# Loading x and the first weight slices through one DMA queue, with the start-up order rearranged

### Which function is being tuned?

```
xn = layernorm(x)                         # x: 8 x 2048 x 2048, one 2048 x 2048 per core
q, k, v = xn @ wq, xn @ wk, xn @ wv       # 16 heads of 128; rotary embedding on q and k
attn = softmax(causal(q k^T / sqrt(128)))
y = x + (attn v) @ wo + xn @ w_ternary^T + bias
```

### Which lines change?

START is rearranged: the V units of tiles 0 to 3 come before tiles 4 and 5, two more units come before tile 8. The x tiles move from SyncE's queue to GpSimd's, in one order with the first weight slices: tiles 0 to 3, wk, wv, tiles 4 to 7, wq, tiles 8 to 15; the semaphore waits between the two queues go. SyncE keeps the rotary tables (each after a tile of its chunk has landed) and small constants. ScalarE normalizes a tile two items ahead instead of three, and takes the reciprocal deviation of tiles below 8 three items ahead instead of four. VectorE computes a tile's mean term ahead of a unit's rotation instead of behind it.

```
-START = [T0 T1 T2 T3 U0 U1 T4 T5 U2 U3 U4 T6 T7 U5 U6 T8 U7 T9 U8 T10 U9 T11 U10 U11 U12 T12 U13 T13 U14 T14 U15 T15]
-START += [("U", u_) for u_ in range(16, NSTART)]
+START = [T0 T1 T2 T3 U0 U1 U2 U3 T4 T5 U4 T6 T7 U5 U6 U7 U8 T8 U9 T9 U10 T10 U11 T11 U12 U13 T12 U14 T13 U15 T14 U16 T15]
+START += [("U", u_) for u_ in range(17, NSTART)]
...
 # ScalarE
-                    t = start_tile(k + 3)
+                    t = start_tile(k + 2)
                     if t is not None:
                         normalize(t)
+                    t = start_tile(k + 3)
+                    if t is not None and t < 8:
+                        rstd_of(t)
                     t = start_tile(k + 4)
-                    if t is not None:
+                    if t is not None and t >= 8:
                         rstd_of(t)
...
 # VectorE
-                    if k >= 0:
-                        ev, x = START[k]
-                        if ev == "T":
-                            evac_second_half(x)
-                        elif UNITS[x][0] in ("K", "Q"):
-                            rotate(x)
+                    ev, x = START[max(k, 0)]
+                    if k >= 0 and ev == "T":
+                        evac_second_half(x)
                     t = start_tile(k + 3)
                     if t is not None:
                         mean_term(t)
+                    if k >= 0 and ev == "U" and UNITS[x][0] in ("K", "Q"):
+                        rotate(x)
                     t = start_tile(k + 4)
                     if t is not None:
                         stats(t)
...
 # GpSimd
-                load_w(wk, wk_d, 0, dWk)
-                e.wait_ge(dX[0], 32)
-                load_w(wv, wv_d, 0, dWv)
-                e.wait_ge(dX[2], 32)
-                load_w(wq, wq_d, 0, dWq)
+                for t in range(NT):
+                    if t == 4:
+                        load_w(wk, wk_d, 0, dWk)
+                        load_w(wv, wv_d, 0, dWv)
+                    if t == 8:
+                        load_w(wq, wq_d, 0, dWq)
+                    if t >= 4:
+                        e.wait_ge(aN, t - 3)
+                    e.dma_start(out=XS[t % 4][:, :], in_=bass.AP(x_d.tensor, ...)).then_inc(dX[t % 4], 16)
...
 # SyncE
-                for t in range(NT):
-                    if t >= 4:
-                        e.wait_ge(aN, t - 3)
-                    if t == 4:
-                        e.wait_ge(dWk, 16)
-                    if t == 6:
-                        e.wait_ge(dWv, 16)
-                    if t == 8:
-                        e.wait_ge(dWq, 16)
-                    e.dma_start(out=XS[t % 4][:, :], in_=bass.AP(x_d.tensor, ...)).then_inc(dX[t % 4], 16)
-                    if t % 4 == 3:
-                        e.dma_start(out=tab[:, ...], in_=bass.AP(tab_d.tensor, ...)).then_inc(dTab[t // 4], 16)
-                    if t == 3:
-                        for cst, cst_d in ((tri, tri_d), (one, one_d), (onf, onf_d)):
-                            e.dma_start(out=cst[:, :], in_=cst_d).then_inc(dC2, 16)
+                for c in range(CH):
+                    e.wait_ge(dX[1], 16 * (c + 1))
+                    e.dma_start(out=tab[:, ...], in_=bass.AP(tab_d.tensor, ...)).then_inc(dTab[c], 16)
+                for cst, cst_d in ((tri, tri_d), (one, one_d), (onf, onf_d)):
+                    e.dma_start(out=cst[:, :], in_=cst_d).then_inc(dC2, 16)
```

More of the change, by code:

```diff
@@ L140 @@
 IT_Q = END_IT[NPROJ - 1]
-START = [("T", 0), ("T", 1), ("T", 2), ("T", 3), ("U", 0), ("U", 1), ("T", 4), ("T", 5), ("U", 2), ("U", 3), ("U", 4),
-         ("T", 6), ("T", 7), ("U", 5), ("U", 6), ("T", 8), ("U", 7), ("T", 9), ("U", 8), ("T", 10), ("U", 9), ("T", 11),
-         ("U", 10), ("U", 11), ("U", 12), ("T", 12), ("U", 13), ("T", 13), ("U", 14), ("T", 14), ("U", 15), ("T", 15)]
-START += [("U", u_) for u_ in range(16, NSTART)]
+START = [("T", 0), ("T", 1), ("T", 2), ("T", 3), ("U", 0), ("U", 1), ("U", 2), ("U", 3), ("T", 4), ("T", 5), ("U", 4),
+         ("T", 6), ("T", 7), ("U", 5), ("U", 6), ("U", 7), ("U", 8), ("T", 8), ("U", 9), ("T", 9), ("U", 10), ("T", 10),
+         ("U", 11), ("T", 11), ("U", 12), ("U", 13), ("T", 12), ("U", 14), ("T", 13), ("U", 15), ("T", 14), ("U", 16),
+         ("T", 15)]
+START += [("U", u_) for u_ in range(17, NSTART)]
 for k_, (ev_, x_) in enumerate(START):
@@ L789, in add_bias @@
                     e.tensor_tensor(out=XA[a % 4][:, :], in0=XA[a % 4][:, :], in1=BS[cb % 2][:, :], op=ALU.add).then_inc(gB, 1)
-                load_w(wk, wk_d, 0, dWk)
-                e.wait_ge(dX[0], 32)
-                load_w(wv, wv_d, 0, dWv)
-                e.wait_ge(dX[2], 32)
-                load_w(wq, wq_d, 0, dWq)
+                for t in range(NT):
[6 more added lines that the diff above has]
+                        e.wait_ge(aN, t - 3)
+                    e.dma_start(out=XS[t % 4][:, :], in_=bass.AP(x_d.tensor, t * 128 * E, [[E, 128], [1, E]])).then_inc(dX[t % 4], 16)
                 for g in range(1, NP):
@@ L859, in _ @@
                 e.dma_start(out=idn[:, :], in_=idn_d).then_inc(dC, 16)
-                for t in range(NT):
-                    if t >= 4:
-                        e.wait_ge(aN, t - 3)
-                    if t == 4:
-                        e.wait_ge(dWk, 16)
-                    if t == 6:
-                        e.wait_ge(dWv, 16)
-                    if t == 8:
-                        e.wait_ge(dWq, 16)
-                    e.dma_start(out=XS[t % 4][:, :], in_=bass.AP(x_d.tensor, t * 128 * E, [[E, 128], [1, E]])).then_inc(dX[t % 4], 16)
-                    if t % 4 == 3:
-                        e.dma_start(out=tab[:, (t // 4) * 1024:(t // 4 + 1) * 1024],
-                                    in_=bass.AP(tab_d.tensor, (t // 4) * 1024, [[2 * S, 128], [1, 1024]])).then_inc(dTab[t // 4], 16)
-                    if t == 3:
-                        for cst, cst_d in ((tri, tri_d), (one, one_d), (onf, onf_d)):
-                            e.dma_start(out=cst[:, :], in_=cst_d).then_inc(dC2, 16)
+                for c in range(CH):
+                    e.wait_ge(dX[1], 16 * (c + 1))
+                    e.dma_start(out=tab[:, c * 1024:(c + 1) * 1024],
+                                in_=bass.AP(tab_d.tensor, c * 1024, [[2 * S, 128], [1, 1024]])).then_inc(dTab[c], 16)
+                for cst, cst_d in ((tri, tri_d), (one, one_d), (onf, onf_d)):
+                    e.dma_start(out=cst[:, :], in_=cst_d).then_inc(dC2, 16)
                 load_wf(0)
```

### Where does the old version spend its time?

One profiled execution on the slowest core, in us unless ns is written; L12 is line 12 of the kernel. 1 busy time (PEld: TensorE's weight loads), 2 busy tenths in 40 slices (PEclk: granted clock), 3 DMA queues, 4 the chain that ended last, 5 costly groups with the idle time before them and its releaser, 6 DMA issues.

```text
span 1489.5 us, 24473 instructions; the slowest of 8 cores (1476.4 to 1489.5 us)
## 1 busy us (share of the span) xinstructions
PE 1405.7 (94%) x7842; PEld 767.5 (52%) x7986; DVE 764.1 (51%) x1301; ACT 586.7 (39%) x771; POOL 113.4 (8%) x96
## 2 busy tenths in 40 slices
PE   2677999999999999999999999999999999999998
PEld 1444674474475466466457447544444444444444
DVE  3556437736746855986995886774420110110121
ACT  3444366666666555555555555554310000000000
POOL 0000000000000000000000000000011121121132
PEclk9979999999999999999999999999999999999999
DMA  8851723435344224397377566227664353455253
GB/s 209 189 184 33 98 64 93 79 94 113 80 92 101 38 47 72 85 155 150 75 135 146 107 128 128 58 90 180 161 190 144 82 151 113 96 133 118 85 155 128
DMA packets 173562, 170.58 MB, mean 115 GB/s; under 512 B 72448, under 2 KB 138112, under 8 KB 171392
## 3 DMA queue, kind: packets, MB, share of 16 engines
q1 hardware_dynamic: 104848, 113.17, 27.8%
q0 software_dynamic: 57792, 33.56, 17.5%
q10 hardware_dynamic: 10800, 22.29, 4.0%
HBM read 157.45 MB, written 36.70 MB: 130 GB/s over the span
## 4 chain that ended last, share of the span: by engine, by line
PE 80%; DVE 8%; DMA 6%; issue 4%; ACT 1%; DVEq 0%; ACTq 0%; SPq 0%; POOLq 0%
PE pj L350 22%; PE pj L340 14%; PE sc L467 7%; PE sc L450 6%; PE pj L467 4%; PE pv L467 4%; PE pj L330 3%; PE pv L450 3%; PE pj L450 3%; DVE tt L648 2%; PE sc L384 2%; PE pv L408 2%; PE pv L407 2%; PE sc L383 2%; DMA wk_s<-wk 2%
## 5 line engine op out<-in xcount | busy, mean ns | idle before, releaser
L551 ACT ACTIVATE et<-sc,bias 128x1024 bf16<-128x1024 f32 x320 | 315.2, 985 | 252.0 <-PE sc L384 154.2
L340 PE MATMUL pj<-wv_s,xnT 128*128 128x256 bf16 x2048 | 246.8, 274 | 11.9 <-ACT xnT L502 8.9
L350 PE MATMUL pj<-xnT,wk_s 128*128 128x512 bf16 x1000 | 241.1, 381 | 13.0 <-ACT xnT L502 11.9
L350 PE MATMUL pj<-xnT,wq_s 128*128 128x512 bf16 x999 | 242.8, 383 | 1.3 <-issue 0.2
L340 PEld LDWEIGHTS pj<-wv_s,xnT 128*128 128x128 bf16 x2048 | 200.3, 98 | 56.0 <-issue 12.8
L648 DVE TENSOR_TENSOR tt<-rr,tab_s 128x1024 bf16<-128x1024 bf16 x128 | 156.9, 1226 | 13.3
L350 PEld LDWEIGHTS pj<-xnT,wk_s 128*128 128x128 bf16 x1024 | 99.7, 98 | 123.8 <-issue 14.9
L350 PEld LDWEIGHTS pj<-xnT,wq_s 128*128 128x128 bf16 x1024 | 100.3, 99 | 115.1 <-issue 4.1
L668 DVE TENSOR_TENSOR acc<-acc,et 128x1024 f32<-128x1024 f32 x96 | 117.4, 1222 | 48.6 <-ACT et L551 47.5
L734 DVE TENSOR_TENSOR ob<-sc,xa 128x512 f32<-128x512 f32 x32 | 22.1, 692 | 185.1 <-PE sc L467 185.1
L789 POOL TENSOR_TENSOR xa<-xa,bs 128x512 f32<-128x512 f32 x64 | 80.9, 1264 | 358.3 <-DMA xa<-x 237.7
(11 more groups left out here) (97 smaller groups left out, 1518.3 us busy)
## 6 DMA issues: line engine op xcount, KB each, us to landing
wst<-wf SPq DMA_DIRECT2D x64, 512.0 KB, 4.5
xst<-x SPq DMA_DIRECT2D x16, 1024.0 KB, 7.7
xa<-x SPq DMA_DIRECT2D x64, 256.0 KB, 4.1
y<-ob ACTq DMA_DIRECT2D x64, 256.0 KB, 3.9
wk_s<-wk POOLq DMA_DIRECT2D x8, 1024.0 KB, 11.7
wv_s<-wv POOLq DMA_DIRECT2D x8, 1024.0 KB, 10.9
wq_s<-wq POOLq DMA_DIRECT2D x8, 1024.0 KB, 11.6
wtT_scr<-wtT SPq DMA_DIRECT2D x32, 256.0 KB, 3.4
```

The source lines that it names most:

```text
L340: mm = e.matmul(bank[:, (k // 16) * 256:(k // 16 + 1) * 256], cols(xnT, eb * S + tile * 128, 128, NT * S), cols(wv, eb * 256, 256, NT * 25 ...
L350: mm = e.matmul(bank[:, :], cols(w, s * 256 + (a % 2) * 128, 128, NT * 256), cols(xnT, s * S + c * 512, 512, NT * S), start=(s == 0), stop ...
L551: e.activation(out=ET[x % NET][:, 0:n], in_=sc[:, 0:n], func=AF.Exp, scale=INV_SQRT_D, bias=bias3[:, :]).then_inc(aE, 1)
```

### What were the times without the change?

| what | value |
|---|---|
| median of 3 runs | 1490.05 us (1488.75 to 1490.68) |
| profiled execution, its own time | 1491.23 us |
| its span, slowest core | 1489.5 us (cores 1476.4 to 1489.5) |
| PE busy | 1405.7 us (94%) |
| DVE (VectorE) busy | 764.1 us (51%) |
| ACT (ScalarE) busy | 586.7 us (39%) |
| PE busy in 0 to 30, 30 to 60, 60 to 90 us | 7.46, 16.51, 18.83 us |
| PE busy in 90 to 120, 120 to 150, 150 to 180 us | 24.36, 20.94, 28.43 us |
| DMA busy share in 0 to 30, 30 to 60, 60 to 90 us | 0.90, 0.82, 0.80 |
| first matmul of attention | 174.15 us |

### Faster or slower?

The edit saved 0.59% of the run time.

| what | before | after |
|---|---|---|
| median | 1490.34 us (1488.75 to 1490.68, 4 runs) | 1481.2 us (1480.76 to 1481.54, 4 runs) |
| ratio after to before | | 0.9941, 95% interval 0.9923 to 0.9958 |
| profiled execution, its span | 1491.23 us, 1489.5 us | 1480.76 us, 1479.2 us |
| cores, shortest to longest span | 1476.4 to 1489.5 us | 1467.1 to 1479.2 us |
| first matmul of attention, mean of 8 cores | 170.0 us | 160.9 us |

What follows compares the result with a forecast made beforehand. In the first 174 us PE waits for operands, and a PE-bound stream follows, so start-up gains should arrive almost in full. Gains of 11 + 1 + 4 = 16 us give 1474 us, range 1463 to 1485.

Steps and rivals of the forecast that it cites:

- The first unit starts near 31 us instead of 41.9, a gain of 11.: Start-up: with tile 4 taken after two K and two V units, VectorE copies tile 3 at about 29 us; gain 11 us.
- wk's landing: Start-up loads: in one queue behind the undisturbed first four tiles, wk should land at about 27 to 29 us.
- That this gain reaches the end: Behind the start-up: a PE-bound stream, PE busy 94% of the span, so start-up gains should arrive almost in full.
- 1 us net: Tiles 4 to 7: PE's 8.94 us wait and 6.11 us of slow matmuls mostly go, statistics stay behind evacuations; 1 us gained.
- About 0.5 us for each of eight tiles, 4 us: Alternating tiles and units: normalize's 2.90 us wait behind a rotation goes, evacuations wait for statistics; 4 us gained.
- The one queue: Start-up loads: wk shared engines with x tiles, later transfers waited by semaphore; one queue brings wv near 38 us, no hand-over.
- The opposite way: x tiles from GpSimd slower or late, 1 us more on each of 16, later wk: 1493 us; slower by over 0.2%: 0.08.

### Why was the prediction right in direction and too large?

The main cause of the measured gain is the new order of statistics: VectorE computes a tile's mean term, for which ScalarE's normalization waits, ahead of a unit's rotation instead of behind it, and ScalarE normalizes a tile, and takes the deviation of the first eight, one item later. From 75 to 150 us normalization waited 15.2 us for mean terms before, and not at all with the new order. That order alone, on the kernel before, took 1481.46 us, as the whole change does (1481.2); the whole change without it took 1489.09. The mean term ahead of the rotation is its larger half: in the whole change, putting it back alone costs 3.4 us, putting ScalarE's order back alone nothing measurable (1481.13), and both 7.7. The prediction gave this order 4 us of its 16; the rest it put on parts that together bring nothing on top. That 1481.2 lies in its range is luck: the 11 us that carried the forecast did not reach the end, and the part that did was counted at half its size.

- **"The first unit starts near 31 us instead of 41.9, a gain of 11."** The event is there: 30.4 us on the slowest core, 29.9 against 39.0 us as means, 9.1 earlier, because VectorE copies tile 3 at 28.8 us and no longer behind tile 4's statistics. wk's landing, forecast at 27 to 29 us, was near: PE waited for it until 30.4.
- **That this gain reaches the end** is the step that failed. Moving two V units ahead of tiles 4 and 5, and nothing else, starts the first unit at 31.2 us and leaves the kernel at 1490.87 us. The whole new order of tiles and units alone gives 1490.43. Tile 8 is transposed at 82.6 to 87.6 us in all eleven kernels, wherever the first unit starts (29.9 to 45.8 us): PE's lead turns into waits for tiles 4 to 8. With the two V units moved, the unit behind tile 7 still waits for tile 7's copy, which VectorE takes behind the statistics of tile 8, and tile 8 lands at 70 us (72.5 before, each on one core): that unit starts at 73.4 us instead of 74.1. In the change the lead does become two more units ahead of tile 8.
- **"1 us net" for tiles 4 to 7**, gained on top of the 11, was wrong in sign. The lead of 9.1 us at the first unit is 4.0 at the fourth V unit, the one behind tile 7 (74.1 before, 70.1 after): tile 4 lands at 41.8 us behind wk and wv, and the copy of tile 5 again stands behind statistics, those of tile 7.
- **"About 0.5 us for each of eight tiles, 4 us"**, because normalization no longer waits behind a rotation, was the right mechanism with too small a size. Tiles 8 to 15 took 57.3 us before and 50.1 after, 7.2 less, and 49.0 with the new order of statistics alone, 8.3 less. The rows it was read from, 7.45 us from tile 9 to 10, hardly moved (7.33), though the wait of 2.90 us is gone there too: something else, not shown here, paces these tiles. With the new order of statistics alone the gain came from tile 8 to 9 (6.1 us before, 4.3 with it) and from tile 11 to 15 (36.3 and 30.3). On the way to tile 15, normalization had waited 3.26 us for a mean term behind a rotation.
- **Why the parts do not add up.** With the new order of statistics alone, the three pieces up to attention are 83.2 us to tile 8, 49.0 to tile 15 and 28.6 behind it; with the whole change 84.7, 50.1 and 26.0. Both come to 161 us. The two units gained ahead of tile 8 are missing later as work for PE, one in tiles 8 to 15 and one behind them. In tiles 8 to 15 PE is not the limit (busy for 41.34 us of 53.00 with the whole change): the stretch has one unit fewer and is still 1.1 us longer.
- **The one queue.** The prediction thought the loads cost time before. In the whole change the one queue is worth 2.9 us (1484.35 with the loads put back alone): with the old loads the first V unit waits for wv until 44.9 us instead of 39.1. As the only change it costs 1.9 us (1492.72), since tile 4 then lands later and VectorE waits 16.53 us for it, on the slowest core, before it copies tile 3.
- **The opposite way**, that x tiles come slower from GpSimd and eat the gain, did not happen. They do take longer from issue to landing, 9.0 to 12.3 us in the median of a core against 6.8 to 8.1, with other transfers ahead of them in the queue, and 0.53 us of GpSimd each; but the loads put back make the kernel slower, not faster.

Left open: why the two halves of the order overlap as they do (3.4 us and nothing singly, 7.7 together), what either half brings alone on the kernel before, and whether the new order of statistics with the new loads but the old order of tiles and units would do still better; none of these was tried.

### What carries over to other kernels?

Ask of every early start where the next fixed point is: here tile 8 was transposed at 82.6 to 87.6 us whatever ran before it, so a lead of 8 us for PE bought nothing by itself. In an engine that takes its instructions in order, look for the small ones that others wait for (here 0.21 us) behind large ones that nobody waits for yet (a rotation of four instructions, 2.2 us busy); moving one ahead, with its partner on ScalarE, gave the whole gain. When a change has several parts, run the least conspicuous one alone: a part that looks like tidying may be the cause.

### What did the runs show of the hardware that was not expected?

The eight cores, with the same program, fall into two groups of four. Before, the first weight slice takes 23.99 to 25.86 us on cores 0, 3, 4 and 7, of which the spans are 1476.4 to 1477.7 us, and 26.57 to 28.25 us on cores 1, 2, 5 and 6, with 1486.5 to 1489.5 us. In the kernel with the new order of statistics alone the later group is cores 1, 3, 4 and 7. Of the cores 0 and 1, 2 and 3, 4 and 5, 6 and 7, one of each two is in the later group: this held in 102 executions of the kernels of this case, with 6.0 to 14.2 us between the two and 10.7 in the median. In the first 30 us before the change, each core of the later group moved 198 GB/s, the others 211 to 236. It is not the start of the first unit that parts them: after the change it comes at 29.7 to 30.4 us on all eight cores, and the spans of the groups still differ by 8.5 us and more. What does was not tried. The time of the kernel is that of the later group, so one core's timeline should be compared with one of the same group, or means over all.

A tile of 1 MB issued by GpSimd landed, on the slowest core, after 5.2 us at the least and 9.0 us in the median. The Trainium skill, "DMA: Bandwidth & Descriptors", section "Anatomy of one DMA — SWDGE (gpsimd) path", gives about 2.0 us fixed plus the bytes at 436 GB/s, an estimate of 4.4 us for 1 MiB by that page; the trace, with eight cores loading and other transfers ahead in the queue, lies above it.
